# Local attention layers: dense keys and values in two row halves, a new plan of PSUM banks, one rotation product, and new orders of work

### What is the reference?

```python
xn = _layernorm(x)                       # x: 1 x 2048 x 128
s = full_attention(xn) + bo              # 16 heads of 8, all 2048 keys
y = xn
for i in range(6):                       # the local layers
    y = attn_layer(shift_tokens(y), Wqkv[i], q_scale[i], k_scale[i], Wo[i]) + y
    y = ffn_layer(shift_tokens(y), ln_g[i], ln_b[i], W1[i], b1[i], W2[i], b2[i]) + y
out = x + s * _silu(y)

def attn_layer(x, Wqkv, qs, ksc, Wo):    # 16 heads of 64, windows of 32 tokens
    q, k, v = split(x @ Wqkv)
    q, k = l2norm(q) * qs, l2norm(k) * ksc
    q = q * cos * scale + rotate_half(q) * sin * scale
    k = k * cos / scale + rotate_half(k) * sin / scale
    # each window of 32 queries attends to its own 32 keys and the 32 before
    sim = where(mask, -max, q @ look_back(k).T * 8.0)
    return (softmax(sim) @ look_back(v)) @ Wo

def ffn_layer(x, g, bln, W1, b1, W2, b2):
    a, gate = split((layernorm(x) * g + bln) @ W1 + b1)
    return a * gelu(gate) @ W2 + b2
```

### What was edited?

Keys (`kT`) and values (`vwin`) lose the zeros: the two heads of a pair lie in rows 0 to 63 and 64 to 127, and each head has a matmul of its own with 64 rows and 64 columns in place of one with 128 rows and 128 columns for the pair. The heads of the two row halves write to different banks, so that maxima, exponentials, denominators and divisions go by even and odd heads (`SIDE`) and wait for both halves of the scores or products. Queries and keys now share two banks (`qk`), and values, scores and turned probabilities two others (`svp`); the out-projection moves from `ff` to `norm`. A rotation is one product of 1024 elements with a table of cosines and sines side by side, and GpSimd adds the sine part with its halves exchanged. The norms of queries and keys are computed together. The table and the split input have two buffers each. Every engine has a new order of work, with lags 0 to 3 in place of 0 to 5. The memset of `vwin` and the column `halves` go.

```diff
+def turn_products(dve, out, x, tab):
+
+    wide = [P, PAIRS, 2, HD]
+    return dve.tensor_tensor(out, x.unsqueeze(2).broadcast_to(wide), tab.unsqueeze(1).broadcast_to(wide), ALU.mult)
+
+
+def add_turned(pool, turned):
+
+    a, b = (turned[:, :, k].rearrange("p h (s d) -> p h s d", s=2) for k in range(2))
+    return pool.tensor_tensor(a, a, b[:, :, ::-1], ALU.add)
...
+            "x_hi": keep("x_hi", [P, 2, P], F32R),
+            "x_lo": keep("x_lo", [P, 2, P], F32R),
+            "tab": keep("tab", [P, 2, 2, 2, HD]),
         }
...
-        values = HGROUPS * SEQ // 2
-        first["vwin"] = big[:, 0:values].rearrange("p (c a q d) -> p c a q d", c=NWIN, a=2, q=PAIRS)
-        first["vtile"] = big[:, values:].rearrange("p (n d) -> p n d", n=4)
+        values = NWIN * PAIRS * HD
+        first["vwin"] = big[:, 0:values].rearrange("p (c q d) -> p c q d", c=NWIN, q=PAIRS)
+        first["vtile"] = big[:, values:values + 4 * INNER].rearrange("p (n d) -> p n d", n=4)
...
-                    need(pool, v_rotq[h], at(n - 1))
-                    need(pool, v_rotk[h], kv(n - 1))
-                pool.tensor_tensor(tab[:], rope_sb[:, t], scales[:, :, l, :], ALU.mult).then_inc(g_tab, 1)
+                    need(pool, v_rotq[h], at(n - 2))
+                    need(pool, v_rotk[h], kv(n - 2))
+                pool.tensor_tensor(tab[:, n % 2], rope_sb[:, t], scales[:, :, l, :].unsqueeze(2).broadcast_to([P, 2, 2, HD]),
+                                   ALU.mult).then_inc(g_tab, 1)
...
                 pool.wait_ge(v_rotq[h], at(n))
-                pool.tensor_tensor(rot[:, 0, HEADS[h]], rot[:, 0, HEADS[h]], rot2[:, 0, HEADS[h]],
-                                   ALU.add).then_inc(g_addq[h], 1)
+                add_turned(pool, turned[:, 0, HEADS[h]]).then_inc(g_addq[h], 1)
...
-                 (add_k, 0, 1, kv), (normalize_q, 0, 1, at), (normalize_q, 1, 1, at), (normalize_k, 0, 1, kv),
-                 (add_k, 1, 1, kv), (table, None, 0, kv)))
+            run(((add_q, 0, 1, at), (add_q, 1, 1, at), (split_share, None, 2, kv), (table, None, 0, kv),
+                 (normalize_q, 0, 1, at), (normalize_q, 1, 1, at), (add_k, 0, 1, kv), (add_k, 1, 1, kv),
+                 (normalize_k, 0, 1, kv), (normalize_k, 1, 1, kv)))
 
         @block.vector
...
-                    need(dve, p_v[h], kv(n - 1))
-                    need(dve, p_k[h], kv(n - 1))
-                    need(dve, p_q[h], at(n - 1))
-                dve.tensor_copy(x_hi[:], XS[:, t * P:(t + 1) * P]).then_inc(v_xhi, 1)
+                    need(dve, p_v[h], kv(n - 2))
+                    need(dve, p_k[h], kv(n - 2))
+                    need(dve, p_q[h], at(n - 2))
+                dve.tensor_copy(x_hi[:, n % 2], XS[:, t * P:(t + 1) * P]).then_inc(v_xhi, 1)
...
-            def rotate(part, ps, h, done):
-                x3 = ps[:, h, :].rearrange("p (h d) -> p h d", d=HD)
-                hh = HD // 2
-                dve.tensor_tensor(rot[:, part, HEADS[h]], x3,
-                                  tab[:, 2 * part].unsqueeze(1).broadcast_to([P, PAIRS, HD]), ALU.mult)
-                for a, b in ((0, hh), (hh, 0)):
-                    last = dve.tensor_tensor(rot2[:, part, HEADS[h], a:a + hh], x3[:, :, b:b + hh],
-                                             tab[:, 2 * part + 1, a:a + hh].unsqueeze(1).broadcast_to([P, PAIRS, hh]),
-                                             ALU.mult)
-                last.then_inc(done, 1)
+            def rotate(n, part, h, done):
+                turn_products(dve, turned[:, part, HEADS[h]], qk[:, h, :].rearrange("p (h d) -> p h d", d=HD),
+                              tab[:, n % 2, part]).then_inc(done, 1)
 
...
             def maxima(n, h):
-                dve.wait_ge(p_s[h], at(n))
-                dve.tensor_reduce(mx[:, HEADS[h]], ks[:, h, :].rearrange("p (h k) -> p h k", k=KEYS), AX.X,
+                for g in BOTH:
+                    dve.wait_ge(p_s[g], at(n))
+                dve.tensor_reduce(mx[:, SIDE[h]], svp[:, h, :].rearrange("p (h k) -> p h k", k=KEYS), AX.X,
                                   ALU.max).then_inc(v_max[h], 1)
 
             def less_max(n, h):
                 dve.wait_ge(v_max[h], at(n))
-                need(dve, p_pt[h], at(n - 1))
-                dve.tensor_tensor(prob[:, HEADS[h]], ks[:, h, :].rearrange("p (h k) -> p h k", k=KEYS),
-                                  mx[:, HEADS[h]].unsqueeze(2).broadcast_to([P, PAIRS, KEYS]),
+                for g in BOTH:
+                    need(dve, p_pt[g], at(n - 1))
+                dve.tensor_tensor(prob[:, SIDE[h]], svp[:, h, :].rearrange("p (h k) -> p h k", k=KEYS),
+                                  mx[:, SIDE[h]].unsqueeze(2).broadcast_to([P, PAIRS, KEYS]),
                                   ALU.subtract).then_inc(v_sub[h], 1)
 
             def denominators(n, h):
                 dve.wait_ge(a_exp[h], at(n))
-                dve.tensor_reduce(den[:, HEADS[h]], prob[:, HEADS[h]], AX.X, ALU.add).then_inc(v_den[h], 1)
+                dve.tensor_reduce(den[:, SIDE[h]], prob[:, SIDE[h]], AX.X, ALU.add).then_inc(v_den[h], 1)
                 dve.wait_ge(v_den[h], at(n))
-                dve.reciprocal(rden[:, HEADS[h]], den[:, HEADS[h]]).then_inc(v_rden[h], 1)
+                dve.reciprocal(rden[:, SIDE[h]], den[:, SIDE[h]]).then_inc(v_rden[h], 1)
 
             def divide(n, h):
-                dve.wait_ge(p_pv[h], at(n))
                 dve.wait_ge(v_rden[h], at(n))
-                need(dve, p_ot[h], at(n - 1))
-                dve.tensor_tensor(on[:, HEADS[h]], turns[:, h, :].rearrange("p (h d) -> p h d", d=HD),
-                                  rden[:, HEADS[h]].unsqueeze(2).broadcast_to([P, PAIRS, HD]),
+                for g in BOTH:
+                    dve.wait_ge(p_pv[g], at(n))
+                    need(dve, p_ot[g], at(n - 1))
...
@@ -1125,12 +1119,12 @@
                     last = dve.tensor_tensor(XS[HIGH, c + P:c + P + 1], edge[HIGH], YS[HIGH, c + P:c + P + 1], ALU.add)
                 last.then_inc(v_x, 1)
 
-            run(((scale_y, None, 5, fed), (denominators, 0, 4, at), (gain_y, None, 5, fed), (rotate_k, 0, 3, kv),
-                 (denominators, 1, 4, at), (sum_k, 1, 3, kv), (divide, 0, 4, at), (gated, None, 5, fed),
-                 (divide, 1, 4, at), (sum_k, 0, 3, kv), (residual_x, None, 5, fed), (split_x_high, None, 2, kv),
-                 (split_x_low, None, 2, kv), (rotate_k, 1, 3, kv), (sum_q, 1, 2, at), (sum_q, 0, 2, at),
-                 (rotate_q, 0, 2, at), (residual_y, None, 4, at), (rotate_q, 1, 2, at), (maxima, 0, 3, at),
-                 (less_max, 0, 3, at), (maxima, 1, 3, at), (less_max, 1, 3, at)))
+            run(((gain_y, None, 3, fed), (sum_k, 1, 1, kv), (denominators, 1, 2, at), (denominators, 0, 2, at),
+                 (divide, 1, 2, at), (divide, 0, 2, at), (rotate_k, 0, 1, kv), (gated, None, 3, fed),
+                 (rotate_k, 1, 1, kv), (residual_x, None, 3, fed), (split_x_high, None, 0, kv),
+                 (split_x_low, None, 0, kv), (residual_y, None, 2, at), (rotate_q, 0, 0, at), (sum_q, 0, 0, at),
+                 (rotate_q, 1, 0, at), (maxima, 0, 1, at), (maxima, 1, 1, at), (less_max, 0, 1, at),
+                 (less_max, 1, 1, at), (sum_q, 1, 0, at), (scale_y, None, 2, fed), (sum_k, 0, 0, kv)))
 
         @block.scalar
...
+            def norms(n):
+
+                parts = slice(1 if WORK[n] in KEYS_ONLY else 0, 2)
                 act.wait_ge(v_const, 4)
                 for h in BOTH:
                     act.wait_ge(v_ssq[h], at(n))
-                act.activation(clamped[:, 0], ssum[:, 0], ACT.Relu, bias=tiny[:, 0:1]).then_inc(a_clq, 1)
-                act.wait_ge(a_clq, at(n))
-                act.activation(lognorm[:, 0], clamped[:, 0], ACT.Ln, bias=tiny[:, 1:2]).then_inc(a_lnq, 1)
-                act.wait_ge(a_lnq, at(n))
+                    act.wait_ge(v_ssk[h], kv(n))
+                act.activation(clamped[:, parts], ssum[:, parts], ACT.Relu, bias=tiny[:, 0:1]).then_inc(a_clamp, 1)
+                act.wait_ge(a_clamp, kv(n))
+                act.activation(lognorm[:, parts], clamped[:, parts], ACT.Ln, bias=tiny[:, 1:2]).then_inc(a_lognorm, 1)
+                act.wait_ge(a_lognorm, kv(n))
                 for h in BOTH:
                     need(act, g_mulq[h], at(n - 1))
-                act.activation(rnorm[:, 0], lognorm[:, 0], ACT.Exp, scale=-0.5).then_inc(a_nq, 1)
-
-            def norms_k(n):
-                act.wait_ge(v_const, 4)
-                for h in BOTH:
-                    act.wait_ge(v_ssk[h], kv(n))
-                act.activation(clamped[:, 1], ssum[:, 1], ACT.Relu, bias=tiny[:, 0:1]).then_inc(a_clk, 1)
-                act.wait_ge(a_clk, kv(n))
-                act.activation(lognorm[:, 1], clamped[:, 1], ACT.Ln, bias=tiny[:, 1:2]).then_inc(a_lnk, 1)
-                act.wait_ge(a_lnk, kv(n))
-                for h in BOTH:
                     need(act, g_mulk[h], kv(n - 1))
```

(153 more changed lines are left out.)

103 lines of the change are left out of this document (42 added, 61 removed).

### What does the profiler show before the change?

How to read it: one execution, slowest core, us unless ns; L and a number is a source line. 1 busy time by engine, 2 the same in 40 slices (tenths; PEclk the granted TensorE clock), 3 DMA queues, 4 the chain that set the end, 5 groups by cost and what they waited for, 6 DMA issues and landing times. The chain is left out here.

```text
span 528.1 us, 14157 instructions; the slowest of 8 cores (525.1 to 528.1 us)
## 1 busy us (share of the span) xinstructions
PE 477.8 (90%) x5058; PEld 351.7 (67%) x5058; DVE 436.0 (83%) x911; ACT 438.9 (83%) x900; POOL 264.9 (50%) x225
## 2 busy tenths in 40 slices
PE   0688999999979999999989789999999999999983
PEld 0454444455457887888877567777788888888762
DVE  5749589997669899899878788999999999999652
ACT  2752589988788998999979988989999999989763
POOL 5033001113367674668751878547667676747500
PEclk9998589999999999999999999999999999999998
DMA  5059601110033242124441143414225221522210
GB/s 149 1 105 282 249 1 41 42 41 1 2 83 95 75 113 81 51 72 120 116 142 31 40 123 90 162 38 121 69 70 191 81 71 30 149 80 72 54 39 10
DMA packets 24148, 44.65 MB, mean 85 GB/s; under 512 B 4752, under 2 KB 9120, under 8 KB 23696
## 3 DMA queue, kind: packets, MB, share of 16 engines
q1 hardware_dynamic: 22672, 41.89, 27.4%
q0 software_dynamic: 688, 1.41, 1.4%
q10 hardware_dynamic: 720, 0.46, 0.3%
HBM read 19.49 MB, written 0.13 MB: 37 GB/s over the span
## 5 line engine op out<-in xcount | busy, mean ns | idle before, releaser
L955 POOL TENSOR_TENSOR rotn<-rot,rnorm 128x512 f32<-128x512 f32 x82 | 85.0, 1047 | 44.7 <-ACT rnorm L1187 40.9
L523 DVE TENSOR_REDUCE part<-banks 128x2 f32<-128x1024 f32 x64 | 75.4, 1220 | 10.3 <-PE banks L684 9.8
L951 POOL TENSOR_TENSOR rot<-rot 128x512 f32<-128x512 f32 x40 | 51.1, 1279 | 63.3 <-DVE rot L1005 63.2
L629 ACT ACTIVATE prob<-ps_e 128x512 f32<-128x512 f32 x128 | 69.3, 597 | 8.6 <-PE ps_e L725 7.0
L1207 ACT ACTIVATE kT<-turns,halves 128x512 f32<-128x512 f32 x84 | 53.5, 696 | 9.6 <-PE turns L1266 8.5
L1277 PE MATMUL banks<-w_hi,x_hi 128*128 128x512 f32 x120 | 56.4, 470 | 4.2 <-issue 3.5
L1005 DVE TENSOR_TENSOR rot<-banks,tab 128x256 f32<-128x256 f32 x156 | 57.9, 411 | 0.0
L1002 DVE TENSOR_TENSOR rot<-banks,tab 128x512 f32<-128x512 f32 x78 | 53.2, 682 | 4.5 <-POOL tab L938 2.6
L1266 PE MATMUL turns<-ident,rotn 128*128 128x128 f32 x328 | 47.2, 276 | 7.5 <-POOL rotn L955 5.6
L944 POOL TENSOR_TENSOR rot<-rot 128x512 f32<-128x512 f32 x38 | 48.1, 1282 | 4.4 <-DVE rot L1005 4.4
L1277 PE MATMUL banks<-w_hi,x_lo 128*128 128x512 f32 x120 | 47.4, 395 | 0.0
(11 more groups left out here) (174 smaller groups left out, 1133.2 us busy)
## 6 DMA issues: line engine op xcount, KB each, us to landing
big<-big SPq DMA_DIRECT2D x120, 128.0 KB, 2.4
w_raw<-in_lqkv SPq DMA_DIRECT2D x18, 512.0 KB, 3.8
big<-big SPq DMA_DIRECT2D x80, 64.0 KB, 2.0
wo_sb<-in_lwo SPq DMA_DIRECT2D x6, 512.0 KB, 5.3
w_sb<-in_lw SPq DMA_DIRECT2D x6, 384.0 KB, 5.8
ks<-w_hi SPq DMA_DIRECT2D x8, 256.0 KB, 7.3
w_sb<-in_lw SPq DMA_DIRECT2D x6, 192.0 KB, 5.8
xin<-in_x_all SPq DMA_DIRECT2D x4, 256.0 KB, 7.6
```

The lines of the kernel that those rows point to most:

```text
L523: dve.tensor_reduce(part[:, n % 2, i // CHUNK, :, i % CHUNK:i % CHUNK + 1], ps_s[:, u % SRING], AX.X, ALU.max).then_inc(v_max, 1)
L629: act.activation(prob[:, u % PSLOTS], ps_e[:, ESLOT["exp", u] % ERING], ACT.Exp, scale=GD ** -0.5).then_inc(a_exp, 1)
L951: pool.tensor_tensor(rot[:, 1, HEADS[h]], rot[:, 1, HEADS[h]], rot2[:, 1, HEADS[h]], ALU.add).then_inc(g_addk[h], 1)
L955: pool.tensor_tensor(rotn[:, part, HEADS[h]], rot[:, part, HEADS[h]], rnorm[:, part, HEADS[h]].unsqueeze(2).broadcast_to([P, PAIRS, HD]), ...
```

### How fast was the old version?

| | |
|---|---|
| time, median of 3 runs | 531.97 us (529.32 to 532.96) |
| profiled execution, span of the slowest core | 528.1 us (cores 525.1 to 528.1) |
| TensorE matmul busy | 477.8 us, 90% |
| TensorE weight load busy | 351.7 us, 67% |
| ScalarE busy | 438.9 us, 83% |
| VectorE busy | 436.0 us, 83% |
| GpSimd busy | 264.9 us, 50% |
| mean granted TensorE clock, dies 0 and 1 | 0.983 and 0.979 |

### What was expected?

The prediction took TensorE alone to set the attention step, at 16 to 17 us. Its sum, 17 full steps at 0.9 us, some 15 us less, gave 517 us, 8 times in 10 between 494 and 560.

### Did it help?

The kernel now needs 11.2% more time.

The changed kernel takes 589.1 and 590.0 us where the kernel before takes 528.8 to 533.0: 1.1122 times as long, with a 95% interval of 1.1058 to 1.1186, so about 59 us more.

The account below looks back on a forecast made before the run.

Parts of the forecast that it names:

- ScalarE's busy time: In an attention step, one masked key copy per half, fewer carries and norm operations: ScalarE falls from 17.07 to about 14.5 us.
- a rotation: On VectorE, a rotation of 1.50 us becomes one of 1024 elements, about 1.25 us; some 0.8 us a step over four.
- The row halves: In TensorE's products, if row halves overlap, 128 records at 13 ns take about 1.7 us, where 64 took 1.88.
- TensorE's work in a step: In an attention step, TensorE's busy time falls from 17.66 us to 16 to 17, and the step by about 1.
- VectorE's: In an attention step, VectorE's busy time falls from 16.38 to 15.6 us through shorter rotations.
- The rival told beside the forecast: On TensorE, 4416 records at 25 ns: 46 us more, less 10 for gaps closed, 568 us; slower by over 1%: 0.32.
- The sum: Over the attention steps, TensorE alone sets the step: 17 full steps at 0.9 us, some 15 us less.
- scores, maxima and exponentials, which now wait for both halves: In an attention step, this waiting takes part of what the freed engines give; no size was given.

### Why was the prediction wrong?

**What was forecast.** About 15 us less: ScalarE and VectorE get less work, TensorE alone then sets the step, and its small matmuls overlap in the two row halves, so that a step falls by about 1 us. The kernel became 59 us slower.

**Right: the sizes of most pieces.** ScalarE's busy time fell from 438.9 to 390.6 us, and a rotation takes 1.22 us where 1.25 was estimated. The row halves do run side by side: 128 records of the products take 1.55 us where 64 took 1.88. TensorE's work in a step without a stall fell from 17.66 to 16.46 us, within the 16 to 17 us that were forecast. VectorE's is the exception: forecast to fall to 15.6 us a step, it is 16.6, as two instructions that the change hardly touches became 1.0 us longer (part 2 below). The rival told beside the forecast, that each added record costs 25 ns to issue, is wrong in its mechanism: the records come 12 ns apart. Its 568 us lay nearer to the outcome by luck.

**Wrong: that TensorE, having the least slack, would run without gaps.** The sum took the old step, 17.66 busy of 17.80 us, as a property of the work. It was one of the orders. From the first products of the local layers to the last, TensorE now stands idle 79.8 us, where it stood idle 14.5 us. It is busy 331.3 us, where it was busy 333.5: the 1.2 us that a step's work shrank by came to almost nothing in the sum, at a mean granted clock of 0.95 there in place of 1.00. The main cause of the loss is this idle time, 65 us more, on the engine that sets the pace, and it has three parts:

1. *The exponentials, 21 us.* The forecast said that scores, maxima and exponentials, which now wait for both halves, take part of the gain, and gave it no number. TensorE waits 1.4 us a step for them: four VectorE operations of 0.64 us stand between the last score and the last exponential, only about 2 us of other TensorE work lies beside them, and ScalarE's list has the exponentials behind two operations that wait for TensorE themselves. Leaving out the row maxima and their subtraction gave 5 us; with the exponentials moved ahead of those two operations as well, and on TensorE the gates behind the products, the kernel took 568.3 us in place of 589.6.

2. *The split input, 14 us.* Each step's input is split into a high and a low part. VectorE's cast to the high part took 0.23 us on average before and 0.79 us after, and the low part 0.49 and 0.94, though neither is touched but for a second buffer. The new orders set them beside GpSimd's additions and normalizations, and VectorE waits until GpSimd's instruction ends (timelines of the changed kernel):

```profile
387.62 0.66 DVE L987 CAST x_hi<-XS 128x128 fp32r<-128x128 f32 x1
388.31 1.03 DVE L994 TENSOR_TENSOR x_lo<-XS,x_hi 128x128 fp32r<-128x128 f32 x1
```

```profile
386.92 1.28 POOL L102 TENSOR_TENSOR turned<-turned 128x512 f32<-128x512 f32 x1 [0.63 <-DVE turned L96]
388.15 2.10 POOL L953 TENSOR_TENSOR rotn<-turned,rnorm 128x512 f32<-128x512 f32 x2
```

The cast ends when the addition does (388.20 and 388.28 us), the subtraction just after the first of the two normalizations, at 389.34. This is so throughout: all 20 casts of the local layers start beside an instruction of GpSimd and end 0.08 or 0.09 us behind it, and 17 of the 20 subtractions do so 0.15 us behind one. The wait is not new, only more frequent: in the kernel before, 5 of 20 subtractions met a normalization so and took 1.13 to 1.17 us, the other 15 took 0.29. The next queries wait for the subtraction. With GpSimd's normalization of the keys cut to an eighth, which leaves out work, the kernel took 575.5 us, and that wait of the queries fell from 11.7 to 1.4 us. The Trainium skill, in "SBUF — State Buffer", sections "SBUF: two separate sides" and "Who interferes with whom", calls the port pair that VectorE and GpSimd share an exclusive lock, held for a whole instruction; the trace agrees: the cast takes 0.23 us alone, and up to 1.04 us, about as long as one normalization, beside GpSimd.

3. *Instruction fetch and the clock behind it, the remaining 29 us (read from the trace).* The forecast doubled the number of matmuls and asked only what each costs and whether they overlap. They do overlap, and so a run of 128 records, 256 instructions with the weight loads, is used up in 1.6 us. TensorE then stands still in the middle of the run without waiting for a semaphore: 16 stalls, 27.5 us, each ending 1.2 to 1.5 us after a 16 KB instruction packet has landed. Behind five of them the granted clock fell to 1.2 GHz, which makes part of that step slower (a matmul of 512 columns 0.63 us in place of 0.40). With the zero-padded form put back, and half as many records of scores and products, no such stall was left, and 42 packets were fetched in place of 59. With the first two parts mended together the kernel took 558.3 us; its steps without a stall are back at 17.1 to 17.7 us, and its trace holds 29.8 us of stalls. Doing the products in two runs with other work between them took the stalls inside products from 16.1 to 7.4 us, though that order made each step without a stall 0.9 us longer and took 600.2 us. The Trainium skill, in "Runtime: NRT & Kernel Launch", section "Instruction fetch mechanics", has the crossing of a 16 KB block mostly hidden behind the pace of issue; here, at one matmul and one weight load in 12 ns, it was not hidden, and the measurement decides.

The first two parts were measured as 21 us and 14 us alone and 31 us together, and 29 us are left, close to the 59 in sum. That the 29 us are the stalls and the clock behind them is read from the trace; no run took the stalls away and left the rest as it was. It is also a balance: with the first two parts mended TensorE is idle 57.5 us from the first products to the last, 43 us more than before, of which the stalls are 29.8, and it has 11 us less work. When the dense keys and values alone were undone under the new orders, all stalls went and the kernel still took 596.9 us, since each step became 2 us longer. So the dense halves are worth 2 us a step (some 40 us over 20 steps, an estimate), and the stalls that they bring and the clock behind them take most of that back. The new pieces under the old orders were not run, so how much of the first two parts comes from the orders, and how much from the shared banks and the waits for both halves, is not shown.

No run shows a gain from the work that was taken off ScalarE: in a step of 18.9 us without a stall ScalarE is busy 14.7 us and VectorE 16.6, so neither is full, while TensorE waits for results that are late more by their place in a list than by their length.

### What carries over to other kernels?

A full engine in the old profile does not show that its work bounds the new one: when all orders change, follow the longest chain between two pieces of work of that engine through the other engines' lists, and count what stands in its shadow. Before an operation is made cheaper, look at what stands ahead of it in its queue; in this case a shorter chain ahead of the exponentials gave 5 us, and moving them forward in their queue, with one TensorE operation moved behind what needs them, another 16. And when matmuls are cut into more and smaller ones, count instructions per microsecond as well as columns, and look for idle time in the middle of a run that waits for no semaphore.

### What was not expected of the hardware?

- TensorE used up a run of 64-row by 32-column matmuls at 12 ns each, weight load included, and then stood still for up to 3.9 us (6.2 us in the kernel with both waits mended) until instructions had been fetched; the 16 KB packets ahead of these stalls were 0.9 to 1.6 us under way, and TensorE went on 1.2 to 1.5 us after they had landed (up to 1.7 us in that other kernel).
- A VectorE cast of 128 elements a partition, 0.23 us alone, took up to 1.04 us beside a GpSimd instruction. VectorE's additions that read PSUM were not held up: at 386.87 us one of them started 0.05 us ahead of a GpSimd addition of 1.28 us and took 0.36 us, and the next took 0.34 us beside it, the averages of both kernels.
